# A graph network's routed layers: the cells of the prologue alternate between two pairs of PSUM banks, and VectorE evacuates the second half of each

## The edit

In the prologue, even cells use the banks G and ZY, odd cells the banks F[0] and F[1]. ScalarE copies half 0 of each cell; VectorE copies half 1, one cell behind the `pick` that it makes. ScalarE issues the store of a cell after its copy of the next cell's half 0, waiting for both halves. A bank pair is reused two cells later (`behind=2`), so the semaphores of the copies start at 2 instead of 1. In the main loop the cells still use G and ZY, and ScalarE copies both halves; the counts there are shifted by one to match. Sizes, transfers and matmuls are unchanged.

```diff
@@ -210,7 +210,7 @@
         spill_of = G[:, 2 * SLOTS:2 * SLOTS + 3 * SPILL]
         count_at = C[:, 0:1]
         line = C[:, 0:REL_W]
-        Y = [G, ZY]
+        Y = [[G, ZY], [F[0], F[1]]]
 
         s_x = [sem(f"s_xin{i}") for i in range(NP)]
         s_src = sem("s_src")
@@ -574,7 +574,7 @@
                                           spill_of, ACT.Copy)
                 last.then_inc(s_kept, 1)
 
-            def evacuate_Y(l, cell, p, half):
+            def evacuate_Y(l, cell, p, half, banks=0):
                 at = cell + (l - 2) * CELLS
                 if half:
                     eng.wait_ge(s_Y[1], at + (YRING + 1))
@@ -582,11 +582,12 @@
                     eng.wait_ge(s_Y[0], at + 1)
                     eng.wait_ge(s_y_dram[p], cell * (16 // YRING) + ((l - 2) * CELLS + YRING - p) * (16 // YRING))
                 eng.activation(y_sb[0:SPAN, p, half * 2 * PARTSW:(half + 1) * 2 * PARTSW],
-                               Y[half][0:SPAN, 0:2 * PARTSW], ACT.Copy).then_inc(s_Y_sb[half], 1)
+                               Y[banks][half][0:SPAN, 0:2 * PARTSW], ACT.Copy).then_inc(s_Y_sb[half], 1)
 
             def store_Y(l, cell, p):
                 r = l - 2
-                eng.wait_ge(s_Y_sb[1], cell + (r * CELLS + 2))
+                eng.wait_ge(s_Y_sb[0], cell + (r * CELLS + 3))
+                eng.wait_ge(s_Y_sb[1], cell + (r * CELLS + 3))
                 eng.dma_start(y_dram[r].rearrange("(e j) n -> e j n", j=SPAN)[bass.ds(cell, 1), :, :]
                               .rearrange("a j n -> (a j) n"), y_sb[0:SPAN, p, :]).then_inc(s_y_dram[p], 16)
 
@@ -594,8 +595,8 @@
             eng.activation(rel[:, :], dst_sb, ACT.Copy).then_inc(s_target, 1)
             eng.sem_inc(s_R, 1)
             eng.sem_inc(s_A_sb, LEAD)
-            eng.sem_inc(s_Y_sb[0], 1)
-            eng.sem_inc(s_Y_sb[1], 1)
+            eng.sem_inc(s_Y_sb[0], 2)
+            eng.sem_inc(s_Y_sb[1], 2)
             for p in range(YRING):
                 eng.sem_inc(s_y_dram[p], 16)
             eng.wait_ge(s_srcs, 2)
@@ -623,12 +624,16 @@
                 if l >= 2:
                     for place in range(UNROLL):
                         eng.activation(index_p[:, place, :], spill[:, place, :], ACT.Copy).then_inc(s_index_p, 1)
-                    with eng.Fori(0, EARLY // UNROLL) as trip:
-                        e0 = eng.snap(trip * UNROLL, min_val=0, max_val=CELLS)
+                    def early_trip(e0, first):
                         for place in range(UNROLL):
-                            evacuate_Y(l, e0 + place, place % YRING, 0)
-                            evacuate_Y(l, e0 + place, place % YRING, 1)
-                            store_Y(l, e0 + place, place % YRING)
+                            evacuate_Y(l, e0 + place, place % YRING, 0, place % 2)
+                            if not (first and place == 0):
+                                store_Y(l, e0 + (place - 1), (place - 1) % YRING)
+
+                    early_trip(0, True)
+                    with eng.Fori(0, EARLY // UNROLL - 1) as trip:
+                        early_trip(eng.snap(trip * UNROLL + UNROLL, min_val=0, max_val=CELLS), False)
+                    store_Y(l, EARLY - 1, (EARLY - 1) % YRING)
 
                 def advance(places):
                     eng.reg_add(groups, groups, places)
@@ -804,7 +809,7 @@
             def project(l, n, cell=None):
                 eng.wait_ge(s_A_sb, n + (LEAD + 2))
                 if cell is not None:
-                    eng.wait_ge(s_Y_sb[1], cell + ((l - 2) * CELLS + 1))
+                    eng.wait_ge(s_Y_sb[1], cell + ((l - 2) * CELLS + 2))
                 for k in range(LAYER_K[l]):
                     last = eng.matmul(Z, A_sb[:, k, :], W_sb[l][:, k, :],
                                       start=(k == 0), stop=(k == LAYER_K[l] - 1))
@@ -857,14 +862,14 @@
                                           start=(t % 3 == 0), stop=(t >= 2))
                 last.then_inc(s_fill, 1)
 
-            def feed(l, cell, b, p, half):
+            def feed(l, cell, b, p, half, banks=0, behind=1):
                 at = cell + (l - 2) * CELLS
                 if not half:
                     eng.wait_ge(s_pick, at + 5)
-                eng.wait_ge(s_Y_sb[half], at + 1)
+                eng.wait_ge(s_Y_sb[half], at + (3 - behind))
                 for i in range(2):
                     slot = 2 * half + i
-                    last = eng.matmul(Y[half][0:SPAN, i * PARTSW:(i + 1) * PARTSW],
+                    last = eng.matmul(Y[banks][half][0:SPAN, i * PARTSW:(i + 1) * PARTSW],
                                       pick[:, p, slot * SPAN:(slot + 1) * SPAN],
                                       parts[:, bass.ds(b, 1), :].rearrange("p a n -> p (a n)"),
                                       start=True, stop=True)
@@ -901,9 +906,10 @@
                         e0 = eng.snap(trip * UNROLL, min_val=0, max_val=CELLS)
                         for place in range(UNROLL):
                             b = eng.snap((e0 + place) % BLOCKS, min_val=0, max_val=BLOCKS - 1)
-                            feed(l, e0 + place, b, place % YRING, 0)
-                            feed(l, e0 + place, b, place % YRING, 1)
-                    eng.wait_ge(s_Y_sb[1], (l - 2) * CELLS + EARLY + 1)
+                            feed(l, e0 + place, b, place % YRING, 0, place % 2, 2)
+                            feed(l, e0 + place, b, place % YRING, 1, place % 2, 2)
+                    eng.wait_ge(s_Y_sb[0], (l - 2) * CELLS + EARLY + 2)
+                    eng.wait_ge(s_Y_sb[1], (l - 2) * CELLS + EARLY + 2)
 
                 def head(i, n, h):
                     eng.wait_ge(s_A_sb, n + (LEAD - 1))
@@ -1325,6 +1331,13 @@
                 eng.wait_ge(s_Y[1], cell + (r * CELLS + 1))
                 eng.tensor_scalar(pick[:, p, :], locs[:, p, :], nth[:, 0:1], None, ALU.is_equal).then_inc(s_pick, 1)
 
+            def evacuate_Y(l, cell, p, banks):
+                r = l - 2
+                eng.wait_ge(s_Y[1], cell + (r * CELLS + YRING + 1))
+                eng.wait_ge(s_y_dram[p], cell * (16 // YRING) + (r * CELLS + YRING - p) * (16 // YRING))
+                eng.tensor_copy(y_sb[0:SPAN, p, 2 * PARTSW:4 * PARTSW], Y[banks][1][0:SPAN, 0:2 * PARTSW])\
+                   .then_inc(s_Y_sb[1], 1)
+
             groups = counter(eng, "vector_groups")
             sweeps = counter(eng, "vector_sweeps")
             routes = counter(eng, "vector_routes")
@@ -1364,10 +1377,16 @@
                 for b in range(BATCHES):
                     init(l, b)
                 if l >= 2:
-                    with eng.Fori(0, EARLY // UNROLL) as trip:
-                        e0 = eng.snap(trip * UNROLL, min_val=0, max_val=CELLS)
+                    def early_trip(e0, first):
                         for place in range(UNROLL):
                             pick_nodes(l, e0 + place, place % YRING)
+                            if not (first and place == 0):
+                                evacuate_Y(l, e0 + (place - 1), (place - 1) % YRING, 1 - place % 2)
+
+                    early_trip(0, True)
+                    with eng.Fori(0, EARLY // UNROLL - 1) as trip:
+                        early_trip(eng.snap(trip * UNROLL + UNROLL, min_val=0, max_val=CELLS), False)
+                    evacuate_Y(l, EARLY - 1, (EARLY - 1) % YRING, 1)
 
                 def trip_of(n, g0, tile0, route, first, m):
                     for place in range(RING):
```

## The program it belongs to

```python
def _rgcn_layer(x, edge_index, edge_type, W, root, bias):
    src, dst = (edge_index[0], edge_index[1])
    h = jnp.einsum('nd,rdf->rnf', x, W)
    msg = h[edge_type, src]
    agg = jax.ops.segment_sum(msg, dst, num_segments=x.shape[0])
    return agg + x @ root + bias
...
h = jnp.maximum(_layernorm(x, axis=-1), 0.0)
x = x + _L1_gnn_ref(edge_index, h, edge_type_8, ...)   # relu between its two layers
```

## Where the time went without the edit

| | before |
|---|---|
| time, median of three runs | 7162.17 us (7150.02 to 7170.09) |
| profiled execution: its time, its span | 7154.26 us, 7152.5 us |
| busy share of the span: PE, DVE, POOL, ACT | 87%, 65%, 63%, 46% |
| feed matmuls to ZY and to G, share of the chain that ended last (whole span) | 2%, 2% |
| copies of the cells' halves (L584), all 1568 of both layers, either bank | median 478 to 487 ns |
| first copies of a cell | layer 2: 4256.3 us from the span's start |

### One profiled run, no edit

The page is one execution under the profiler, slowest core; times in us unless marked ns, Lnnn a source line. Parts: engine busy times, 40 slices in busy tenths (PEclk is TensorE's granted clock), DMA queues, the critical chain, the costliest instruction groups (busy, mean ns, idle before and its releaser), DMA issues.

```text
span 7152.5 us, 165621 instructions
## 1 busy us (share of the span) xinstructions
PE 6243.8 (87%) x44686; PEld 3790.7 (53%) x44686; DVE 4668.2 (65%) x8820; ACT 3298.3 (46%) x9852; POOL 4482.5 (63%) x4738
## 2 busy tenths in 40 slices
PE   5888888888888888888888856999999859999998
PEld 3555555555555444444444433666665535666655
DVE  6777776776776444444444453888888827888887
ACT  4555555555553222222222235666663355666643
POOL 5766676776675777777777750555556514555565
PEclk8777777777777666666666655999999959999999
DMA  3111111111112111111111134555553254555533
GB/s 105 26 24 24 24 24 24 25 24 24 24 24 57 26 26 26 26 26 26 26 26 26 26 104 134 143 142 142 142 141 75 76 158 125 141 142 142 142 86 81
DMA packets 451058, 502.48 MB, mean 70 GB/s; under 512 B 119416, under 2 KB 370296, under 8 KB 450488
## 3 DMA queue, kind: packets, MB, share of 16 engines
q0 software_dynamic: 150912, 154.84, 12.9%
q1 hardware_dynamic: 212280, 231.30, 11.5%
q10 hardware_dynamic: 87808, 115.66, 4.9%
HBM read 366.17 MB, written 139.11 MB: 71 GB/s over the span
## 4 chain that ended last, share of the span: by engine, by line
PE 57%; POOL 19%; issue 12%; DVE 5%; DVEq 3%; ACT 2%; ACTq 1%; DMA 0%; POOLq 0%; SPq 0%; PEldq 0%
POOL rows L450 19%; PE ZY L809 16%; PE A L801 10%; PE A L1022 7%; PE A L1003 6%; PE F L819 5%; PE A L1007 4%; PE ZY L867 2%; PE G L867 2%; DVEq L1261 2%; PE C L831 2%; PE C L833 2%; ACT wide L584 1%; PE G L848 1%; ACTq L590 1%
## 5 line engine op out<-in xcount | busy, mean ns | idle before, releaser
L450 POOL DMA_INDIRECT rows<-table,index x3168 | 2990.9, 944 | 1118.5 <-issue 946.8
L461 POOL DMA_INDIRECT rows_p<-table,index_p x1536 | 1448.6, 943 | 1347.7 <-ACT index_p L735 1072.0
L801 PE MATMUL A<-T,rows 128*64 128x360 f32 (+1 forms) x6336 | 1800.3, 679 | 318.1 <-DMA rows<-table,index 284.0
L1451 DVE TENSOR_TENSOR T<-C,slots_raw 98x1280 bf16<-98x1280 f32 x768 | 1145.7, 1492 | 354.9 <-PE A L1022 352.4
L1251 DVE TENSOR_TENSOR T<-N,coef 128x1440 f32<-128x1440 f32 (+1 forms) x784 | 1296.1, 1653 | 82.3 <-DVE coef L1244 0.5
L539 ACT ACTIVATE A_sb<-A 128x360 f32<-128x360 f32 (+1 forms) x1568 | 707.2, 451 | 1343.5 <-PE A L801 1126.6
L1240 DVE TENSOR_TENSOR N<-N,rel 128x160 f32<-128x160 f32 (+1 forms) x784 | 260.4, 332 | 1402.5 <-PE A L801 1395.4
L809 PEld LDWEIGHTS ZY<-wide,A_sb 128*104 128x104 f32 x7056 | 986.9, 236 | 340.8 <-issue 273.2
L809 PE MATMUL ZY<-wide,A_sb 128*104 128x64 f32 x7056 | 1051.4, 326 | 0.8 <-ACT A_sb L539 0.6
L545 ACT ACTIVATE Z_sb<-ZY 104x64 f32<-104x64 f32 x784 | 175.7, 224 | 1582.9 <-PE ZY L809 1582.9
L801 PEld LDWEIGHTS A<-T,rows 128*64 128x64 f32 x6336 | 457.2, 179 | 834.7 <-issue 399.1
(11 more groups left out here) (166 smaller groups left out, 6303.7 us busy)
## 6 DMA issues: line engine op xcount, KB each, us to landing
y<-wide ACTq DMA_DIRECT2D x784, 144.0 KB
wide<-y SPq DMA_DIRECT2D x768, 147.0 KB
wide<-loc SPq DMA_DIRECT2D x784, 96.0 KB
rows<-table,index POOLq DMA_INDIRECT x3168, 2.4
rows_p<-table,index_p POOLq DMA_INDIRECT x1536
table<-H SPq DMA_DIRECT2D x16, 640.0 KB, 3.9
H<-x SPq DMA_DIRECT2D x2, 3136.0 KB, 11.2
table<-x SPq DMA_DIRECT2D x4, 960.0 KB, 10.1
```

Source lines behind the costliest of these rows:

```text
L450: eng.indirect_dma_start(rows[:, place, t, :], None, table[l], bass.IndirectOffsetOnAxis(ap=index[:, place, t:t + 1], axis=0),).then_inc(s ...
L461: eng.indirect_dma_start(rows_p[:, place, t, :], None, table[l], bass.IndirectOffsetOnAxis(ap=index_p[:, place, t:t + 1], axis=0),).then_i ...
L801: return eng.matmul(A[par][half * D:(half + 1) * D, 0:LAYER_K[l] * WINDOW], rows_t, T[:, par, t, 0:LAYER_K[l] * WINDOW], start=(t < 2), st ...
L1451: eng.tensor_tensor(TB[0:BLOCKS, par, :, :], line[0:BLOCKS, :].unsqueeze(1).to_broadcast([BLOCKS, SLOTS, REL_W]), slot_keys[0:BLOCKS, bass ...
```

## Measured

Run time went down by 0.74%.

The changed kernel takes 7103.76 us (median of four runs, 7099.18 to 7111.54) against 7156.86 us (7150.02 to 7170.09) for the kernel before in the runs beside it. The ratio is 0.9926 with a 95% interval of 0.991 to 0.9942: 53 us less, and by the interval 42 to 64 us. The 7162.17 us of the table before, from which the forecast was counted, is the median of the first three of these four runs.

What follows compares the result with a forecast made beforehand. ScalarE was taken to bound the prologue at 1.47 us a cell, with three limits near 1.1 us after the change. Saving 0.27 to 0.37 us in 224 cells, 60 to 83 us, gave 7088 us, range 7050 to 7130.

Steps and rivals of the forecast that it cites:

- the forecast 1.1 to 1.2: Prologue: three limits meet near 1.1 us a cell, and jitter should put the new cell at 1.1 to 1.2 us.
- ScalarE set the old pace: Prologue before the change: ScalarE's two copies, the store's issue and gaps take 1.47 us a cell; no other engine is full.
- the price of VectorE's copy: Prologue: VectorE's new copy of 384 columns was put at 0.54 us, from 0.815 us for 640 columns.
- The loop of `pick`, matmuls and copy: Prologue: VectorE's order ties 0.32, 0.86, 0.54 and three hand-offs into about 2.1 us for two cells, near 1.1 each.
- the list of limits: Prologue: ScalarE's 1.08 us, VectorE's work of about 1.1 and the two-cell loop near 1.1 meet near 1.1 us.
- the transfers 0.85 us a cell: Prologue: transfers at 164 GB/s and a DMA share of 0.57 allow about 0.85 us a cell.
- The 1.08 us set for ScalarE: Prologue: with one copy taken from ScalarE, its 1.47 us a cell less 0.39 leaves 1.08 us.
- Little is given back: After the prologue: the main loop's waits keep their meaning, so little of the prologues' 60 to 83 us is lost.
- forecast 74 us: Both prologues: 224 cells saving 0.27 to 0.37 us each, 60 to 83 us in all, for a predicted 7088 us.
- The feared way: Prologue: bank pairs don't overlap, 0.65 us more per cell, about 7310 us; slower by over 0.3% had chance 0.03.

## Review

### Why the prediction was right in direction and range, and 16 us too low

**The main cause.** In the prologues a cell went from 1.51 to 1.25 us (means over the 80 us from 4280), because ScalarE gave one of its two copies to VectorE and, with two pairs of banks, TensorE writes one pair while the other is being copied. Both parts are needed: the two pairs of banks alone, with ScalarE copying both halves, took 7166.3 us against 7152.2 (1.55 us a cell), and VectorE's copy alone, on one pair, 7144.6 us (1.40 us a cell). The cell stopped at 1.25 us, and not at the forecast 1.1 to 1.2, because its store has to land before its place in a ring of four buffers can be written again. Over both prologues, from the first copy to the first matmul of the edge groups, the profiles show 170.0 us becoming 145.2 and 173.4 becoming 147.5: 50.7 us together, and the medians differ by 53 us (7156.86 to 7103.76).

**Right: ScalarE set the old pace.** The series of two copies, the store's issue and the gaps, 1.47 us, was called the limit. In layer 2's prologue before the change (4330 to 4355 us) that series holds the chain that ended last: the copies 36.2%, the gaps 34.0%, the issue of the stores 24.6%. With the series kept and only a second pair of banks given, the kernel was no faster (7166.3 us against 7152.2).

**Right: the price of VectorE's copy.** 0.54 us was estimated from an operation of 640 columns; it took 0.55. The loop of `pick`, matmuls and copy, said to need about 1.1 us a cell, did not hold the cell much above that: with a ring of eight places for the copies instead of four the cell fell to 1.13 us, and there the loads of the locals held it, with 85.4% of the chain.

**Wrong: the list of limits.** The prediction named three that meet near 1.1 us, ScalarE's series, VectorE's own work, and the loop through VectorE and TensorE for two cells. It allowed the transfers 0.85 us a cell by their rate (164 GB/s at a share of 0.57) and put the cell at 1.1 to 1.2. It left out the ring in SBUF, the four places that the cells' copies take in turn, and so the time from a store's issue to its landing. In the changed kernel's chain from 4331.01 to 4350.15 us that time is 3.31 to 3.75 us (2.7 to 4.4 from 4264 us to the prologue's end), and the change spends one of the ring's four places by issuing each store a cell late; three cells share the landing and the way to the next issue, 3.83 us, or 1.28 us a cell. At the old pace this held nothing up: a store was issued 1.03 us after its cell's first copy began and its place was wanted four cells, 5.9 us, after that beginning, and ScalarE waited for a landing once in layer 2's whole prologue, for 0.6 us. With a ring of eight and nothing else of the cell's work changed, the kernel took 7073.8 us, a ratio of 0.9884 against 0.9926, and the cell 1.13 us. With each store issued right after its own cell's copies it took 7091.1 us and the cell 1.19 us. The Trainium skill ("DMA: Bandwidth & Descriptors", section "Anatomy of one DMA", for the path issued by GpSimd) has a transfer take 2.0 us plus its bytes over 436,000 per us, an estimate of 2.3 us for these 147,456 bytes. The stores here, issued by ScalarE with DMA busy 0.63 of the time, took longer, and the measured 3.31 to 3.75 us decide.

The 1.08 us set for ScalarE was too much as well, though it cost nothing. It kept the wait for the cell's copies before the issue; in the changed kernel the store issued there is that of the cell before, and its issue starts 0.26 us after the copy does (4337.08 to 4337.34). With a ring of eight two of ScalarE's copies follow each other by as little as 0.69 us (4334.84 to 4335.53).

**A small term left out: the end of the prologue.** "Little is given back" missed that VectorE now works to the last cell. These are rows of VectorE, ScalarE and TensorE around the end of layer 2's prologue in the kernel before (start us, duration us, engine and line, operation, in brackets the idle time before it):

```profile
4418.73 0.52 PE L867 MATMUL ZY<-wide 128*96 x2
4419.06 0.50 DVE L1222 TENSOR_SCALAR N<-N 128x320 f32<-128x320 f32 x1 [1.02 <-issue]
...
4423.49 0.49 ACT L584 ACTIVATE wide<-G 96x384 bf16<-96x384 f32 x1 [0.60 <-PE G L867]
...
4426.25 2.39 PE L801 MATMUL A<-T,rows_head 128*64 128x320 f32 x6 [2.59 <-DVE T L1255]
```

and after the change:

```profile
4394.18 0.49 ACT L584 ACTIVATE wide<-F 96x384 bf16<-96x384 f32 x1 [1.33 <-DMA y<-wide]
4394.25 0.55 DVE L1338 CAST wide<-F 96x384 bf16<-96x384 f32 x1 [1.26 <-DMA y<-wide]
...
4395.13 0.50 DVE L1228 TENSOR_SCALAR N<-N 128x320 f32<-128x320 f32 x1 [0.33 <-issue]
...
4398.86 2.39 PE L806 MATMUL A<-T,rows_head 128*64 128x320 f32 x6 [6.20 <-DVE T L1261]
```

Before, VectorE began to set up the edge groups at 4419.06, with four cells still to be copied; after, it begins behind its own last copy. From ScalarE's last first-half copy to the first matmul it was 2.8 us and is 4.7: 1.9 us given back in each layer. The sum then reads: forecast 74 us (7162 to 7088), 0.33 us for each of 224 cells; measured from the first to the last of ScalarE's first-half copies 26.7 and 27.8 us in the two prologues, 54.5 together or 0.24 us a cell; less 3.8 us at the ends, 50.7 us. By the same first and last copies the mean cell was 1.51 and 1.54 us before and 1.27 and 1.29 after. So the forecast took the new cell 0.13 to 0.15 us too short and the old one 0.04 to 0.07 too short; that the second error made up for part of the first is luck.

**The feared way did not come.** That the pairs of banks would not overlap, with 2.1 us paid for every cell, is refuted by the changed kernel's timeline: ScalarE's copies of three cells follow each other by 1.14 and 1.18 us there (4337.08, 4338.22, 4339.40).

### What to carry to other kernels

When one engine's pace is relieved, the next limit may be a ring of buffers whose transfer hasn't landed: time from issue to landing, divided by the cells that really lie between an issue and the reuse of its place, is a pace of its own (here 3.83 us over three cells, with DMA busy only 0.63 of the time). Deferring a store by one step takes one place from the ring; count that beside the transfers' rate. And a second pair of PSUM banks gave nothing here while one engine made all the copies that empty them, so the two belonged in one change.

### What the runs showed that was not expected

The granted clock after a prologue differs from profile to profile, and with it the stage behind. In the prologues it is 0.50, 1.2 GHz, with matmuls running about 55 to 77% of the time; in the edge groups it rises to 1.00, 2.4 GHz, though not at the same place. These are layer 3's first 20 and next 30 us of edge groups, before the change (stretch; length; busy us and count of PE, PEld, DVE, ACT and POOL; clock; DMA share; GB/s):

```profile
5891.10:5911.10 20.00, 19.20 (x108) 11.35 (x110) 10.57 (x13) 6.78 (x20) 0.00 (x0) 0.65 0.01 1
5911.10:5941.10 30.00, 25.29 (x196) 14.27 (x196) 19.73 (x30) 13.67 (x38) 8.11 (x9) 0.89 0.32 84
```

after the change:

```profile
5841.50:5861.50 20.00, 19.25 (x110) 11.06 (x110) 10.49 (x13) 6.61 (x20) 0.00 (x0) 0.67 0.00 1
5861.50:5891.50 30.00, 25.28 (x134) 13.30 (x132) 15.18 (x22) 9.86 (x26) 5.66 (x6) 0.61 0.23 56
```

and with the ring of eight, with 100 us more:

```profile
5810.40:5830.40 20.00, 19.21 (x114) 11.30 (x114) 10.54 (x13) 6.71 (x21) 0.00 (x0) 0.70 0.08 24
5830.40:5860.40 30.00, 25.28 (x136) 13.28 (x134) 15.55 (x23) 10.10 (x28) 5.65 (x6) 0.60 0.22 57
5860.40:5960.40 100.00, 100.00 (x776) 60.72 (x772) 71.94 (x108) 54.69 (x149) 51.01 (x54) 0.88 0.49 125
```

In all three the clock reached 1.00 and fell back to 0.50 in a pause, in which TensorE ran no matmul for 3.69 us and waited for VectorE. These are the first matmuls behind it, before, after and with the ring of eight:

```profile
5920.63 1.25 PE L1003 MATMUL A<-T,wide 98*128 98x320 bf16 x4 [3.69 <-DVE T L1455]
```

```profile
5870.61 1.25 PE L1009 MATMUL A<-T,wide 98*128 98x320 bf16 x4 [3.69 <-DVE T L1474]
```

```profile
5839.14 1.25 PE L1042 MATMUL A<-T,wide 98*128 98x320 bf16 x4 [3.69 <-DVE T L1507]
```

What differs is how long the clock stayed at 0.50 behind the pause, though matmuls then ran all the time: about 5 us before, 21 us after and 45 us with the ring of eight. From its first edge-group matmul to the end, layer 3 took 1261.3 us before (7152.5 less 5891.2), 1268.3 after (7109.8 less 5841.5) and 1278.4 with the ring of eight (7088.8 less 5810.4). The clock would explain it. An estimate from these rows, the clock missing against the kernel before times the length of the stretch, gives 30 times 0.28, 8 us, after the change, and 30 times 0.29 plus 100 times 0.12, 21 us, with the ring of eight (before the change the 100 us behind the two stretches ran at 1.00); no run took the clock alone apart. So a profile can hide 7 to 17 us of a gain; the profiled spans of before and after differ by 42.7 us, and the prologues in them by 50.7. Whether the denser prologue brings this on or chance does is open. The long stay at 0.50 came behind three of the twelve prologues of the six profiles, one after the change and both with the ring of eight. Elsewhere the clock varied too: with the two pairs of banks alone, and with each store issued right after its own copies, it was 0.64 then 0.89 behind one prologue and 0.50 then 0.85 behind the other.
